# The weighted sum of a batch as one block, with transposed probabilities kept for two batches and a new order of work in the step

## The edit

- `probs_t` gets a second copy, chosen by the batch's parity.
- `weighted` does both halves (32 matmuls, which is eight rounds of four 32-column matmuls) at h = 3 of the next step, ahead of the transposes of head 3.
- The moves into `probs_t` wait for the weighted sum of two batches ago; `normalise` waits for one count a batch.
- The graph layer's aggregation moves from h = 1 to h = 0 and the transposes of h1 from h = 0 to h = 1, with the two `d_ps` banks exchanged; the transposed softmax sums go from h = 2 to h = 3.
- On VectorE and ScalarE several items change place in the step.

```diff
-        probs_t = sb("probs_t", [P, H, C, N])
+        probs_t = sb("probs_t", [P, 2, H, C, N])
...
@@ VectorE
-                wait(dve, pv_mm, b.count(G, h // HG + 1 - G))
-                nc.vector.tensor_copy(probs_t[:, h, :, :], pt_ps[h % 2][:, :, :]).then_inc(pt_out[h % 2], 1)
+                wait(dve, pv_mm, b.count(1, -1))
+                nc.vector.tensor_copy(probs_t[:, b.slot(2), h, :, :], pt_ps[h % 2][:, :, :]).then_inc(pt_out[h % 2], 1)
...
-                    if h == 4 and draining(n):
+                    if h == 5 and draining(n):
                         normalise(b.plus(-1))
                     find_min(b, n, h + 2)
+                    if h == 0 and has(n, 4):
+                        stats_x(b.plus(4))
                     if h == 0 and draining(n):
                         attention_residual(b.plus(-2))
+                    if h == 1 and has(n, 3):
+                        high_part(b.plus(3), yt_s, yt, yt_f, out0_mm, yt_hi)
                     if h == 1 and has(n, 2):
                         high_part(b.plus(2), h1t_s, h1t, h1t_f, v_mm, h1t_hi)
-                    if h == 2 and has(n, 3):
-                        high_part(b.plus(3), yt_s, yt, yt_f, out0_mm, yt_hi)
-                    if h == 2 and has(n, 4):
-                        stats_x(b.plus(4))
-                    if h == 4 and has(n, -1):
+                    if h == (5 if draining(n) else 4) and has(n, -1):
                         if not draining(n):
                             normalise(b.plus(-1))
...
-                    if h == 5 and has(n, 2):
+                    if h == 4 and has(n, 2):
                         qk_high_part(b.plus(2), 0)
...
+                    if h == 7 and has(n, 0):
+                        move_probs(b, 7)
                     if h == 7 and has(n, 2):
                         qk_high_part(b.plus(2), 1)
                     if h == 7 and has(n, 0):
                         invert_sums(b)
-                        move_probs(b, 7)
@@ ScalarE
             def step(b, n):
                 for h in range(H):
-                    if h == 2 and has(n, 3):
+                    if h == 5 and has(n, 0) and not draining(n):
+                        move_probs(b, 4)
+                    if h == 5 and has(n, 2):
+                        qk_move(b.plus(2), 0, bqs)
+                    exponentials(b, n, h + 1)
+                    if h == 5 and has(n, 0) and draining(n):
+                        move_probs(b, 4)
+                    if h == 3 and has(n, 0):
+                        move_probs(b, 2)
+                    if h == 1 and has(n, 3):
                         move_yt(b.plus(3))
-                    exponentials(b, n, h + 1)
-                    if h in (3, 5) and has(n, 0):
-                        move_probs(b, h - 1)
+                    if h == 1 and has(n, 2):
+                        move_h1t(b.plus(2))
...
-                    if h == 0 and has(n, 2):
-                        move_h1t(b.plus(2))
...
-                    if h == 4 and has(n, 2):
-                        qk_move(b.plus(2), 0, bqs)
@@ TensorE
-            def weighted(b, g):
+            def weighted(b):
 
                 wait(pe, v_ready, b.count(1, 1))
                 for half in range(2):
-                    wait(pe, pt_out[half], b.count(HG, 2 * (g + 1)))
-                if g == 0:
-                    wait(pe, attn_f, b.count(1, 0))
-                for c in range(C):
-                    for j in range(HG):
-                        h = HG * g + j
-                        last = nc.tensor.matmul(o_ps[HD * j:HD * (j + 1), g, :],
-                                                v_sb[:, b.slot(4), c, HD * h:HD * (h + 1)],
-                                                probs_t[:, h, c, :], start=(c == 0), stop=(c == C - 1))
+                    wait(pe, pt_out[half], b.count(HG, HG))
+                wait(pe, attn_f, b.count(1, 0))
+                for g in range(G):
+                    for c in range(C):
+                        for j in range(HG):
+                            h = HG * g + j
+                            last = nc.tensor.matmul(o_ps[HD * j:HD * (j + 1), g, :],
+                                                    v_sb[:, b.slot(4), c, HD * h:HD * (h + 1)],
+                                                    probs_t[:, b.slot(2), h, c, :], start=(c == 0),
+                                                    stop=(c == C - 1))
                 last.then_inc(pv_mm, 1)
...
-                    if has(n, 0):
+                    if has(n, 0) and h != 3:
                         transpose_probs(b, h)
...
+                    if h == 0 and has(n, 3):
+                        wait(pe, v_ready, b.count(1, 2))
+                        aggregate(b.plus(3))
                     if h == 0 and has(n, 2):
-                        wait(pe, v_ready, b.count(1, 2))
-                        transpose_h1(b.plus(2))
-                    if h == 1 and has(n, 3):
 
                         if has(n, -2):
                             wait(pe, x2_ready, b.count(1, -1))
                         else:
                             wait(pe, qk_full[1], b.count(1, 2))
-                        aggregate(b.plus(3))
-                    if h == 2 and has(n, -1):
-
-                        if has(n, 2):
-                            wait(pe, h1t_f, b.count(1, 3))
+                        transpose_h1(b.plus(2))
+                    if h == 3 and has(n, -1):
+
+                        if has(n, 3):
+                            wait(pe, yt_f, b.count(1, 4))
...
                         transpose_sums(b.plus(-1))
-                        weighted(b.plus(-1), 1)
+                        weighted(b.plus(-1))
+                    if has(n, 0) and h == 3:
+                        transpose_probs(b, h)
                     if h == 3 and has(n, 2):
-
-                        if has(n, 3):
-                            wait(pe, yt_f, b.count(1, 4))
-                        else:
-                            wait(pe, x2_ready, b.count(1, -1))
+                        wait(pe, h1t_f, b.count(1, 3))
                         project_qk(b.plus(2), 0, wq_s)
...
-                    if h == 5 and has(n, 0):
-                        weighted(b, 0)
```

More of the change, by code:

```diff
@@ L532, in normalise @@
                 wait(dve, zt_ready, b.count(1, 1))
-                wait(dve, pv_mm, b.count(G, G))
+                wait(dve, pv_mm, b.count(1, 1))
                 wait(dve, attn_lo, b.count(1, 0))
@@ L656, in move, with move_yt, move_h1t @@
                 nc.scalar.activation(dst, bank[:, :, :], ACT.Copy).then_inc(ready, 1)
-            def move_yt(b, bank=1):
+            def move_yt(b, bank=0):
                 move(b, yt[:, :, :], d_ps[bank], yt_mm, yt_lo, yt_f)
-            def move_h1t(b, bank=0):
+            def move_h1t(b, bank=1):
                 move(b, h1t[:, :, :], d_ps[bank], h1t_mm, h1t_lo, h1t_f)
@@ L693, in move_probs @@
                 wait(act, pt_mm, b.count(H, h + 1))
-                wait(act, pv_mm, b.count(G, h // HG + 1 - G))
-                nc.scalar.activation(probs_t[:, h, :, :], pt_ps[h % 2][:, :, :], ACT.Copy).then_inc(
+                wait(act, pv_mm, b.count(1, -1))
+                nc.scalar.activation(probs_t[:, b.slot(2), h, :, :], pt_ps[h % 2][:, :, :], ACT.Copy).then_inc(
                     pt_out[h % 2], 1)
@@ L778, in product, with aggregate @@
                 return last
-            def aggregate(b, bank=1):
+            def aggregate(b, bank=0):
                 wait(pe, h0_hi, b.count(1, 1))
@@ L796, in graph_product, with transpose_h1 @@
                 last.then_inc(out0_mm, 1)
-            def transpose_h1(b, bank=0):
+            def transpose_h1(b, bank=1):
                 wait(pe, h1_ready, b.count(1, 1))
```

## The computation

```python
# adj: (256, 256); x: (32, 256, 256)
h = relu(layernorm(x))
x = x + (einsum('nm,bmd->bnd', adj, h) @ weight + bias)
h = relu(layernorm(x))
q, k, v = (h @ Wq + bq, h @ Wk + bk, h @ Wv + bv)      # 8 heads of 32
scores = einsum('bqhd,bkhd->bhqk', q, k) / sqrt(32)
scores = scores + (1.0 - adj) * -1e9
attn = softmax(scores)
x = x + (einsum('bhqk,bkhd->bqhd', attn, v) @ Wo + bo)
```

## Baseline

| | before |
|---|---|
| time, median of 3 runs | 593.5 us (593.28 to 596.29) |
| profiled execution, its own time | 594.53 us |
| its span | 591.9 us |
| TensorE matmul busy | 563.3 us (95%) |
| VectorE busy | 520.5 us (88%) |
| ScalarE busy | 495.8 us (84%) |
| GpSimd busy | 435.7 us (74%) |
| share of TensorE in the chain that ended last | 90% |

### Its profile

How to read it: one execution, slowest core, us unless ns; L and a number is a source line. 1 busy time by engine, 2 the same in 40 slices (tenths; PEclk the granted TensorE clock), 3 DMA queues, 4 the chain that set the end, 5 groups by cost and what they waited for, 6 DMA issues and landing times.

```text
span 591.9 us, 17197 instructions
## 1 busy us (share of the span) xinstructions
PE 563.3 (95%) x5128; PEld 510.7 (86%) x5128; DVE 520.5 (88%) x1752; ACT 495.8 (84%) x1545; POOL 435.7 (74%) x544
## 2 busy tenths in 40 slices
PE   3778999999999999999999999999999999999985
PEld 3678899999999999999999999999999999998863
DVE  5788999998899999889999989999998999988884
ACT  4368988889898888989889898988889889887882
POOL 4765888787778878777888777788777778875311
PEclk9899999999999999999999999999999999999999
DMA  6057666556766556676655667665566766645660
GB/s 213 0 117 176 144 143 152 145 146 163 178 144 158 139 144 155 158 178 142 163 146 134 160 155 179 144 166 145 134 157 153 179 149 160 148 117 141 150 158 36
DMA packets 52971, 86.85 MB, mean 147 GB/s; under 512 B 10256, under 2 KB 11792, under 8 KB 52880
## 3 DMA queue, kind: packets, MB, share of 16 engines
q1 hardware_dynamic: 52736, 85.50, 58.7%
q10 hardware_dynamic: 144, 0.26, 0.1%
HBM read 10.23 MB, written 8.39 MB: 31 GB/s over the span
## 4 chain that ended last, share of the span: by engine, by line
PE 90%; DVE 4%; ACT 3%; issue 2%; DMA 1%; POOL 1%; DVEq 0%; ACTq 0%; POOLq 0%
PE d_ps L776 45%; PE pt_ps L842 18%; PE s_ps L830 12%; PE o_ps L866 10%; PE d_ps L851 2%; PE d_ps L802 2%; ACT probs L685 2%; DMA xt<-in_x_dram 1%; ACT h L642 0%; DVE s_ps L513 0%; DVE qk_s L464 0%; DVE h1t_s L450 0%; DVE attn L535 0%; POOL rs L306 0%; DVE st L470 0%
## 5 line engine op out<-in xcount | busy, mean ns | idle before, releaser
L685 ACT ACTIVATE probs<-s_ps,nmax 128x256 f32<-128x256 f32 x512 | 238.3, 474 | 44.0 <-DVE nmax L513 42.5
L513 DVE CUSTOM_DVE_ANT_0 s_ps<-s_ps,far 128x256 f32<-128x256 f32 x512 | 206.2, 447 | 33.8 <-PE s_ps L830 33.0
L842 PE MATMUL pt_ps<-ident,probs 128*128 128x128 f32 x1024 | 154.0, 273 | 6.9 <-ACT probs L685 5.0
L842 PEld LDWEIGHTS pt_ps<-ident,probs 128*128 128x128 f32 x1024 | 117.4, 140 | 10.6 <-ACT probs L685 9.7
L830 PE MATMUL s_ps<-qk_st 128*128 128x256 f32 x512 | 113.0, 302 | 0.4 <-ACT probs L685 0.4
L685 ACT ACTIVATION_READ_ACCUMULATOR probs<-s_ps,nmax 128x1 f32 x512 | 103.8, 203 | 0.0
L830 PEld LDWEIGHTS s_ps<-qk_st 128*128 128x128 f32 x512 | 78.2, 190 | 25.4 <-issue 24.9
L296 POOL TENSOR_TENSOR qk_s<-qk_f,qk_s 128x512 fp32r<-128x512 f32 x60 | 77.1, 1284 | 26.9 <-DVE qk_s L458 26.9
L522 DVE COPY probs_t<-pt_ps 128x512 f32<-128x512 f32 x128 | 85.5, 668 | 3.7 <-PE pt_ps L842 3.7
L695 ACT ACTIVATE probs_t<-pt_ps 128x512 f32<-128x512 f32 x128 | 77.5, 605 | 5.4 <-PE pt_ps L842 5.2
L513 DVE DVE_READ_ACCUMULATOR2_ANT nmax<- 128x1 f32 x512 | 70.9, 139 | 0.0
(11 more groups left out here) (76 smaller groups left out, 1049.2 us busy)
## 6 DMA issues: line engine op xcount, KB each, us to landing
qk_st<-qk_s SPq DMA_DIRECT2D x512, 128.0 KB, 2.4
xt<-in_x_dram SPq DMA_DIRECT2D x32, 256.0 KB, 3.3
out_dram<-x SPq DMA_DIRECT2D x32, 256.0 KB, 2.6
adj_nat<-in_adj_dram ACTq DMA_DIRECT2D x1, 256.0 KB, 3.8
w_in<-in_L_gnn_weight_dram SPq DMA_DIRECT2D x1, 256.0 KB, 3.9
w_in<-in_L_gnn_Wq_dram SPq DMA_DIRECT2D x1, 256.0 KB, 5.7
w_in<-in_L_gnn_Wk_dram SPq DMA_DIRECT2D x1, 256.0 KB, 6.7
w_in<-in_L_gnn_Wv_dram SPq DMA_DIRECT2D x1, 256.0 KB, 6.3
```

The lines of the kernel that those rows point to most:

```text
L513: last = nc.vector.tensor_tensor_reduce(bank[:, c, :], bank[:, c, :], far[:, c, :], 1.0, BIG, ALU.add, ALU.min, nmax[:, b.slot(2), h, c:c ...
L685: last = nc.scalar.activation(probs[:, h % 4, c, :], s_ps[h % S_BANKS][:, c, :], ACT.Exp, bias=nmax[:, b.slot(2), h, c:c + 1], scale=-1.0, ...
L842: last = nc.tensor.transpose(pt_ps[h % 2][:, d, P * c:P * (c + 1)], probs[:, h % 4, c, P * d:P * (d + 1)], ident[:, :])
```

## Forecast, written ahead of the run

TensorE was taken to bound the kernel, at about 17.2 us a step. The 593.5 us before, less 5.8 over the full steps, plus 1.0 at the end, gave 588.7, likeliest 588.5 us, range 584.5 to 595.0.

## On the chip

Faster: a run takes 1.2% less time than it did.

| | before | changed |
|---|---|---|
| time, median | 593.39 us (592.86 to 596.29, 4 runs) | 586.63 us (585.63 to 588.26, 4 runs) |
| ratio | | 0.9879, 95% interval 0.9838 to 0.9920 |
| profiled execution, its span | 591.9 us | 583.8 us |
| TensorE matmul busy | 563.3 us | 552.6 us |
| VectorE busy | 520.5 us | 486.9 us |

The kernel is 1.2% faster. The profiled execution of the changed kernel is the fastest of its four, which is why the spans differ by 8.1 us and the medians by 6.8 us. A word on the change as told further up: the transposes of h1 stay at h = 0, now behind the aggregation, as the diff shows.

The account below looks back on a forecast made before the run.

Parts of the forecast that it names:

- TensorE sets the step: Stretch 299.2 to 316.4 us: TensorE busy all 17.20 us, VectorE 15.85, ScalarE 15.20, so matmul issue sets a step's length.
- The saving per step: TensorE around the weighted sums: one entry and one exit fewer, about 0.2 us a step, 5.8 us over roughly 29 steps.
- The loss at the end: Last step: half the weighted sum stands behind the last moved probabilities with nothing overlapping it, plus 1 us.
- The slack of the others: Low parts ahead of TensorE: about 1 us left before the earlier aggregation, perhaps 0.5 us before the wq product.
- The feared other side: VectorE waits for h1t and head 6's scores; TensorE then waits 0.4 us a step: about 600 us; chance of slower 0.13.

## Afterwards

### Why the prediction was right, and where its terms were off

**Main cause.** The kernel is 1.2% faster (593.4 to 586.6 us) because the 32-column weighted sums run once a step instead of twice, which saves TensorE one change out of and one into the full-width matmuls. With the sums cut in two again and every other part of the change kept, the kernel took 595.5 us; with four transposes put between the halves, in the same place, it took 596.6 us; the kernel before, measured beside them, took 594.2 us. In both a step, the work between one batch's block and the next batch's, took 17.2 us, as before; in the changed kernel it takes 16.89. The new order of VectorE and ScalarE saves no time of TensorE, but it keeps TensorE fed: with the merge alone, in the old order, the kernel took 612.3 us.

**That TensorE sets the step** was right: busy 17.20 of 17.20 us before and 16.90 of 16.90 after. VectorE's busy time fell by 33.6 us over the kernel at the same time. In the kernel with the new order and the sums still cut in two, TensorE was full at 17.24 us a step, so that relief alone shortened nothing.

**The saving per step was put at 0.2 us and measured 0.34.** This term was mis-sized: the prediction counted only the neighbours of the block, the product for k ahead (1.61 against 1.52) and the score pair behind (0.34 against 0.24). It left out the block itself, which takes 1.86 us merged where two halves took 2.01: each block carries about 0.15 us that does not grow with its matmuls. The new order of TensorE's blocks is no part of the saving by itself (17.24 us a step with the sums cut, 17.23 before). Once the sums are merged, the exchange of aggregation and transposes of h1 is worth 0.06 to 0.07 us a step: without it the kernel took 590.05 us. Up to the last transposes of head 7 the gain is 9.9 us, where 5.8 were forecast.

**The loss at the end was put at 1.0 us and measured 1.8.** The half block with nothing to overlap is 0.9 us of it, as forecast. Not seen was that the softmax sums of the last batch are now inverted behind the move of head 7, so TensorE waits 0.77 us for them. With both undone for the last batch alone, the time from the last transposes to the end fell from 12.3 to 10.4 us. The two errors went against each other, which is why the sum, 588.5 us, lies within 2 us of 586.6 although the first term was off by 4. That closeness is partly luck.

**The slack of the others.** GpSimd's low part of h0 was said to keep about 1 us ahead of the aggregation and keeps 0.5 (312.62 to 313.10); that of h1t was said to keep 0.5 and keeps 1.0 (301.60 to 302.56). Between 60 and 540 us TensorE waits once for the first, 0.6 us, and never for the second.

**The feared other side** was that VectorE waits for the late scores of head 6 and TensorE then waits for VectorE. The first half happened: VectorE waits 1.12 us there. The second did not, because the change also shortened VectorE's way from there to the next batch. The prediction named this danger but did not work out that way, so that the kernel stayed on the good side of it was trusted and not forecast. How near it was is shown by the merge without the new order: 612.3 us, a step of 17.70 us, worse than the 600 us that the prediction gave for this way. There a loop through VectorE sets the step: 10.04 us on VectorE from the scores of head 6 to those of head 2 of the next batch, then 7.66 us back over ScalarE and the merged block. What made VectorE's part so long was not its amount of work. Two casts that take 0.42 us elsewhere took 0.69 and 1.01 us there, because GpSimd was at work when they began, and a 0.23 us wait stood beside them. Two items moved on VectorE, the high part of q ahead of head 7's scores and the move of the last probabilities ahead of the high part of k, brought that part to 8.87 us and the kernel from 612.3 to 592.5 us. The prediction read VectorE's 15.85 us a step as its work; about 1.2 us of it was standing still behind GpSimd. In the kernel before, the h1t cast took 1.19 against 0.42 us and the two q and k casts 0.57 and 0.68 us:

```profile
300.98 0.57 DVE L458 CAST qk_s<-qk_f 128x512 fp32r<-128x512 f32 x1
...
304.25 1.19 DVE L444 CAST h1t_s<-h1t 128x512 fp32r<-128x512 f32 x1
...
312.80 0.68 DVE L458 CAST qk_s<-qk_f 128x512 fp32r<-128x512 f32 x1
```

The Trainium skill, "SBUF — State Buffer", section "SBUF: two separate sides", says that VectorE in a two-port mode and GpSimd take a shared port pair in turn, each for a whole instruction. The casts agree with that: between 60 and 540 us of the eleven traces, 811 casts began while GpSimd was at a 128x512 tile, and 793 of them ended 0.27 to 0.31 us after it. In which mode they run, no trace shows. VectorE's operations on 128x512 tiles from PSUM took at most 0.69 us in every kernel.

### What to carry to other kernels

Where TensorE is full, count how often its stream changes between full-width and column-tiled matmuls, and gather the tiled ones, as each exit and entry together cost 0.34 us here. Before a long block is put into the stream, follow the loop that runs through the other engines from one batch to the next; its length, not their busy share, says whether the block can be afforded. When an operation of VectorE takes longer in one place than in another, look what GpSimd does at that moment, and whether the place is in the loop: here two moves on VectorE were worth 19.8 us.

### What the runs showed of the hardware that was not expected

- A change between 128*128 and 128*32 matmuls costs time on both sides and inside the block: 32 matmuls take 1.86 us, two times 16 take 2.01, the product ahead 0.09 more, a score pair behind 0.10 more.
- The price of a small block depends on what follows it: four transposes take 0.35 us ahead of a product or scores and 0.43 ahead of other transposes; two score matmuls take 0.24 us behind a product and 0.32 behind transposes.
- A cast on VectorE from SBUF to SBUF that begins while GpSimd works on a 128x512 tile ends about 0.28 us after it: 1.19 instead of 0.42 us in the kernel before, and once 1.55 us in the kernel with the new order and the sums cut in two. The other way it was smaller: GpSimd's 1.29 us operation took 1.41 where it began during such a cast (306.62 us, changed kernel).
